# A four-layer graph network on one core: the second layer from its neighbour sums to its experts as one block, and edge records read back in pieces

## The chip, the core and the metric

The kernel runs on one core of one Trainium2 chip. A core has five engines with queues of their own: PE (TensorE, matrix products; its weight loads are listed as PEld), DVE (VectorE), ACT (ScalarE), POOL (GpSimd) and SP (SyncE, which here only issues transfers and waits). Each works its list strictly in order, and they meet through semaphores. Sixteen DMA engines move data between the memory and the on-chip SBUF. The metric is the time of one execution in microseconds (us); lower is better. All numbers are float32.

## The reference, cut to what matters

There are N = 1024 nodes with 512 features, in 8 tiles of 128 nodes, and E = 17408 directed edges. Four layers run in turn, each a message-passing step and a feed-forward step, each with a layer norm ahead of it and added to x. The second layer is the one that is rearranged:

```python
x = x + _L1_gnn_ref(_layernorm(x), edge_index, edge_type_4, edge_weight, ...)
x = x + _L1_ffn_ref(_layernorm(x)[None], L1_ffn_gate_w, ...)[0]

# _L1_gnn_ref, four relations r
for r in range(4):
    w_r = jnp.where(edge_type == r, edge_weight, 0.0)
    total_msg = total_msg + (xs @ W_rel[r] + b_rel[r]) * w_r[:, None]
agg = jax.ops.segment_sum(total_msg, dst) / jnp.maximum(deg, 1.0)[:, None]
h = x @ W_self + b_self + agg
x1 = _layer_norm(x + h, ln1_g, ln1_b)
ffn = gelu(x1 @ W_ffn1 + b_ffn1) @ W_ffn2 + b_ffn2       # 512 -> 1024 -> 512
return _layer_norm(x1 + ffn, ln2_g, ln2_b)

# _L1_ffn_ref: 8 experts of 512 -> 32 -> 512, the best two of each node, at most 160 nodes an expert
probs = softmax(x @ gate_w.T); topk_vals, topk_idx = top_k(probs, 2)
# a node's place in an expert's list is a running count over the nodes; places past 160 are dropped
out = sum over its two experts of weight * (gelu(x @ w1[e] + b1[e]) @ w2[e] + b2[e])
```

The first layer's messages are sums of rows of one node table over the edges; the last layer's message step is a mean over neighbours, a product with the lower half of a 1024 x 512 weight, a bias and a relu.

## The kernel before

A program is a row of stages. Each stage (class `Stage`, L61) takes its buffers and semaphores, runs one block in which each engine has its own list, and ends with a barrier of all engines and the clearing of its semaphores. So nothing of a stage starts before the last engine of the one before it is done.

**First layer.** `prepare` (from L255) sorts the edges into 144 chunks of 128, each of one destination tile. The records of the edges (8 numbers of 32 bytes in rows of 2080 bytes) are scattered to a table in memory, and the stage's last step on SP (L313, L314) reads the 18432 of them back into `rec_s` and waits. Then `aggregate` (L825, tag l0a) starts.

**`aggregate`** sums rows over edges, and is used three times (l0a, l1a in the second layer, l3a in the last). POOL casts the 144 columns of row numbers (L859) and issues one indirect gather of 128 rows per chunk (L863), up to 16 ahead. DVE builds a one-hot matrix per chunk (L879, L882), PE multiplies it with the gathered rows (L925), and DVE adds the product to the destination tile (L890). On DVE and PE the chunks run in a loop of 16 per turn (L894, L931). In l1a and l3a DVE first clears the sums (L871), and PE also makes a dense product for the 8 tiles, 4 ahead of the first chunk and 4 at half (L915); ACT copies each out of PSUM (L849).

**Second layer** (`layer1_messages`, `layer1_experts`). Stage l1n: layer norm and transposes of x (`norm`, L654), while SP loads the four relation weights, their biases, `w_self` and `b_self`; SP's list ends with a wait for all of them (L673). Stage l1t (`node_tables`, L765): 32 products of 128x512 by 512x512 (L799), a bias on DVE (L810), a store of each; POOL scatters edge records; then SP reads them back. Stage l1a: the sums, while SP loads the first weight of the two-layer network. Then seven stages end to end:

- l1u (`relation_update`): POOL adds `b_self` to x (L952); DVE divides by the degree and adds (L961, L966).
- l1p (`norm` with gain and shift): statistics, centring, gain half on POOL (L700) and half on DVE (L719), shift, transposes.
- l1m (`relation_mlp`): 16 hidden blocks of 4 products (L986) with a GELU each on ACT (L1002), then 8 output tiles of 8 products (L994), bias and residual on DVE (L1009, L1011).
- l1q (`norm` with gain and shift, added to X, L726), l1r (`norm`, transposes).
- cg (`capacity_gates`): 32 products of 8 columns for the scores (L1106), then a chain on DVE (L1134 to L1164) with counts on PE in it, transposes of the gates (L1114) and a copy (L1168).
- l1x (`expert_mix`): 4 expert blocks (L1038) with a broadcast of the gates (L1035), GELU, product with the gates (L1062), then 8 output tiles (L1046, L1047) added to X (L1065).

The third layer begins with stage tn. **Last layer.** Stage l3u (`sage_update`, L1227) follows l3a: POOL adds the bias to the dense product (L1240) while DVE divides the sums by the degree (L1274); PE transposes them (L1249), ACT copies them, PE multiplies (L1256).

## Time and profile before

| | us |
|---|---|
| three runs | 2653.13, 2650.22, 2647.70 (median 2650.22) |
| the profiled execution, its own time | 2649.74 |
| its span from first to last instruction | 2648.0 |
| the second layer, from stage l1n to stage tn | 1182.6 to 1789.9 |
| of it, from the end of l1a's last sum to stage tn | 1514.4 to 1789.9 |
| PE / DVE / ACT / POOL busy over the span | 79% / 66% / 25% / 59% |
| granted TensorE clock, mean | 0.925 |

Busy shares are means over stages with different limits. What a step costs is read inside its stage: which wait ends last there. In the rows below a number in square brackets is the idle time ahead of an instruction and what released it; L numbers are lines of the kernel. TensorE's granted clock is a share of 2.4 GHz; its other level, 1.2 GHz, is 0.5.

### The profile page before, as it was taken

To read this page: it belongs to the slowest core of one execution; us is meant where nothing else is said; L and a number is where in the kernel's file an instruction comes from. 1 tells how busy PE (TensorE), PEld (TensorE's weight loads), DVE (VectorE), ACT (ScalarE), POOL (GpSimd) and SP (SyncE) were. 2 spreads that over 40 slices of the span, in tenths; PEclk is the share of its full clock that TensorE was granted. 3 is DMA by queue.
4 is the path that set the end of the run, shared out by engine and by line. 5 is a ranking of instruction groups with operands and counts; after the bars stand their busy time and mean duration, and the time that the engine had idled before them with its cause. 6 is when DMAs were issued, how large, how long until landed. Compare 5 with 4: busy or idle time off the path is not lost. (4 is left out here: it accounts for less than half of the span.)

```text
span 2648.0 us, 23901 instructions
## 1 busy us (share of the span) xinstructions
PE 2085.0 (79%) x5190; PEld 892.6 (34%) x5190; DVE 1742.0 (66%) x4493; ACT 656.6 (25%) x1801; POOL 1562.5 (59%) x1563
## 2 busy tenths in 40 slices
PE   6986887877887879768999759485878777588975
PEld 3442223333433334334333224233222224233232
DVE  7765774588788887761176741526999992466853
ACT  3540001222222222220000010104777773010000
POOL 5774776677777777766677710004888870047720
PEclk9998999998989899998999979678999998799987
DMA  5556664499999999983277600005666640057711
GB/s 190 210 210 164 210 210 136 159 400 398 406 398 397 398 398 402 402 342 119 78 222 210 202 13 0 17 7 181 212 217 223 216 144 17 0 181 210 210 39 52
DMA packets 184319, 542.87 MB, mean 205 GB/s; under 512 B 47132, under 2 KB 49648, under 8 KB 179392
## 3 DMA queue, kind: packets, MB, share of 16 engines
q0 software_dynamic: 136080, 459.45, 48.9%
q1 hardware_dynamic: 48128, 82.20, 9.5%
q8 instruction: 38, 0.62, 0.1%
q14 instruction: 73, 0.60, 0.1%
HBM read 485.86 MB, written 55.69 MB: 205 GB/s over the span
## 5 line engine op out<-in xcount | busy, mean ns | idle before, releaser
L1563 POOL DMA_INDIRECT m0g_rows<-in_L_ffn_w_rows,m_memory x512 | 510.2, 997 | 167.4 <-issue 108.0
L1513 PE MATMUL m_out<-m0g_rows,m_diag 128*128 128x512 f32 x1024 | 494.3, 634 | 126.4 <-ACT m_diag L1463 126.3
L1657 DVE SCALAR_TENSOR_TENSOR m0g_rows<-XL,m0g_rows 128x512 f32<-128x512 f32 x512 | 336.0, 689 | 92.1 <-DMA m0g_rows<-in_L_ffn_w_rows,m_memory 89.5
L1513 PEld LDWEIGHTS m_out<-m0g_rows,m_diag 128*128 128x128 f32 x1024 | 198.6, 201 | 382.2 <-issue 205.1
L1463 ACT ACTIVATE m_diag<-ident,m_value 128x128 f32<-128x128 f32 x512 | 163.6, 390 | 493.8 <-DVE m_value L1663 493.8
L1856 PE MATMUL t_part<-t_mess,t_hot 128*128 128x512 f32 x288 | 159.4, 635 | 85.8 <-DVE t_mess L1901 68.4
L925 PE MATMUL l0a_part<-l0a_rows,l0a_hot 128*128 128x512 f32 x288 | 154.8, 634 | 48.0 <-DMA l0a_rows<-rows,l0a_at 42.9
L1795 POOL DMA_INDIRECT t_rows<-rows,t_at x144 | 165.2, 1147 | 29.6 <-issue 20.8
L1882 DVE TENSOR_TENSOR tg_total<-tg_total,t_part 128x1024 f32 x144 | 174.3, 1210 | 10.0 <-issue 6.9
L642 POOL DMA_INDIRECT by_dst<-loose_d,slot x136 | 133.2, 979 | 76.7 <-issue 40.2
L339 POOL DMA_INDIRECT by_src<-pre_ring,slot x136 | 133.9, 984 | 59.1 <-issue 39.6
L863 POOL DMA_INDIRECT l3a_rows<-rows,l3a_at x144 | 140.0, 973 | 43.9 <-PE l3a_part L925 27.7
L863 POOL DMA_INDIRECT l1a_rows<-rows,l1a_at x144 | 140.0, 972 | 44.0 <-PE l1a_part L925 25.6
L1836 ACT ACTIVATE t_mess<-t_mess,rec_s 128x128 f32<-128x128 f32 x432 | 142.0, 391 | 83.9 <-DVE t_mess L1869 83.9
L863 POOL DMA_INDIRECT l0a_rows<-rows,l0a_at x144 | 136.5, 948 | 44.0 <-PE l0a_part L925 33.5
L925 PE MATMUL l3a_part<-l3a_rows,l3a_hot 128*128 128x512 f32 x288 | 145.4, 619 | 16.8 <-DMA l3a_rows<-rows,l3a_at 12.2
L1805 POOL TENSOR_TENSOR t_mess<-t_rows,t_fil 128x384 f32<-128x384 f32 x144 | 145.4, 1010 | 21.6 <-DVE t_dots L1894 19.3
L925 PE MATMUL l1a_part<-l1a_rows,l1a_hot 128*128 128x512 f32 x288 | 143.3, 617 | 16.7 <-DMA l1a_rows<-rows,l1a_at 10.9
L1857 PE MATMUL t_part<-t_mess,t_hot 128*128 128x512 f32 x288 | 148.1, 596 | 0.0
L1827 ACT ACTIVATE t_dots<-t_rows,rec_s 128x128 f32<-128x128 f32 x432 | 139.8, 386 | 12.7 <-DMA t_rows<-rows,t_at 12.7
L420 PE MATMUL pre_fps<-pre_wf,pre_hid 128*128 128x512 f32 x272 | 127.3, 612 | 18.7 <-DVE pre_ring L576 18.1
L890 DVE TENSOR_TENSOR l3g_agg<-l3g_agg,l3a_part 128x512 f32 x144 | 99.1, 688 | 46.2 <-PE l3a_part L925 43.8
(394 smaller groups left out, 3067.0 us busy)
## 6 DMA issues: line engine op xcount, KB each, us to landing
t_fil<-by_src SPq DMA_DIRECT2D x36, 1040.0 KB, 5.8
m0g_rows<-in_L_ffn_w_rows,m_memory POOLq DMA_INDIRECT x512, 6.3
rows<-l1t_row SPq DMA_DIRECT2D x32, 256.0 KB, 2.0
l1w_w<-in_L_gnn_W_rel SPq DMA_DIRECT2D x4, 1024.0 KB, 9.7
l1h_w<-in_L_gnn_W_ffn SPq DMA_DIRECT2D x2, 2048.0 KB, 7.3
l0a_rows<-rows,l0a_at POOLq DMA_INDIRECT x144, 3.6
l1a_rows<-rows,l1a_at POOLq DMA_INDIRECT x144, 3.7
t_rows<-rows,t_at POOLq DMA_INDIRECT x144, 4.0
```

Source lines behind the costliest of these rows:

```text
L863: pool.indirect_dma_start(rows[q % DEEP][:], None, table, bass.IndirectOffsetOnAxis(ap=at[:, q:q + 1], axis=0))\
L925: pe.matmul(part[j % LEAD][:], hot[j][:], rows[j][:], start=True, stop=True)\
L1463: act.mul(diag[slot][:], c.ident[:], value[slot // PART][:, k:k + 1]).then_inc(spread, 1)
L1513: pe.matmul(out[u][:], diag[slot][:], rows[:, slot, D:2 * D], start=h == 0 and k == 0, stop=h == HEADS - 1 and k == TOPK - 1).then_inc(use ...
L1563: pool.indirect_dma_start(rows[:, slot, :], None, a["L0_ffn_w_rows"], bass.IndirectOffsetOnAxis(ap=memory[T % 2][:, h * TOPK + k:h * TOPK ...
L1657: last = dve.scalar_tensor_tensor(out=rows[:, first + k, 0:D], in0=c.XL[:, T, :], scalar=1.0, in1=rows[:, first + k, 0:D], op0=ALU.mult, o ...
L1795: pool.indirect_dma_start(rows[q % RING][:], None, c.rows[0:N, :], bass.IndirectOffsetOnAxis(ap=at[:, q:q + 1], axis=0))\
L1805: pool.tensor_tensor(mess[k][:, VB:VB + 3 * P].rearrange("p (a f) -> p a f", a=3), rows[q % RING][:, P:4 * P].rearrange("p (a f) -> p a f" ...
L1836: last = act.mul(mess[k][:, VA + d * P:VA + (d + 1) * P], mess[k][:, Q:Q + P], c.rec_s[:, q, S_U + d:S_U + d + 1])
L1856: pe.matmul(part[k][:, 0:D], hot[k][:], mess[k][:, P:P + D], start=True, stop=True)
L1857: pe.matmul(part[k][:, D:2 * D], hot[k][:], mess[k][:, P + D:P + 2 * D], start=True, stop=True)\
L1882: dve.tensor_tensor(there, there, part[q % MADE][:], ALU.add).then_inc(added, 1)
```

## The change

- Reading back `rec_s` leaves `prepare` and moves into l0a, in four pieces of 16, 32, 48 and 48 columns, each with a semaphore. POOL and DVE wait for a piece when they come to its first chunk, and POOL casts row numbers piece by piece, in all three aggregates by the same code (one piece where there is no list).
- The loops of `aggregate` on DVE and PE are written out, all 144 chunks. A dense product stands ahead of every 16th chunk; DVE evicts it 8 chunks later with an addition: of the bias in l3a, of x + `b_self` in l1a, where DVE makes x + `b_self` itself. ACT no longer takes part.
- `node_tables` waits for each relation's weight by itself; the norm stage only issues the loads (14 in place of 10, the gains and shifts of both norms among them). Stage l1w has semaphores and so a barrier of its own.
- l1u to l1x become one stage, `relation_tail`, with its weights loaded at its start. The two halves of the nodes are pipelined, the norms run tile by tile on DVE, transposes stand between PE's products, the scores are made with the gate weight as the stationary operand (8 products of 512 columns and 8 small transposes), and the expert blocks stand between the scores and the gates.
- `sage_update` loses POOL's bias.

```diff
-                sp.dma_start(c.rec_s[:], c.by_src.rearrange("(p c) f -> p c f", p=P)[:, :, 0:RS]).then_inc(reloaded, 16)
-                sp.wait_ge(reloaded, 16)
 ...
+                if begun:
+                    for there, source, sem in begun:
+                        sp.dma_start(there, source).then_inc(sem, 16)
 ...
+                others[0].finish(sp, others[1])
 ...
+                    if t == 0:
+                        pe.wait_ge(loaded[r], 32)
 ...
+                def _(sp):
+                    for k, first in enumerate(edges_of[:-1]):
+                        sp.dma_start(rec[:, first:edges_of[k + 1], :], pieces[0][:, first:edges_of[k + 1], :])\
+                            .then_inc(refilled[k], 16)
+                    for sem in refilled:
+                        sp.wait_ge(sem, 16)
 ...
                 for q in range(CH):
+                    if q in starts:
+                        if pieces:
+                            pool.wait_ge(refilled[starts[q]], 16)
+                        end = edges_of[starts[q] + 1]
+                        pool.tensor_copy(at[:, q:end], rec[:, q:end, index]).then_inc(placed, 1)
+                        pool.wait_ge(placed, starts[q] + 1)
 ...
+                def evict(t):
+                    dve.wait_ge(dense_made, t + 1)
 ...
+                    dve.tensor_tensor(dense[1][:, t, :], dense_out[t % 2][:], addend, ALU.add).then_inc(dense_kept, 1)
+
+                for chunk in range(CH):
+                    if dense and len(dense) > 3 and chunk % RUN == 0 and chunk // RUN < NT:
+                        there = dense[3][:, chunk // RUN, :]
+                        dve.tensor_tensor(there, there, dense[2][:], ALU.add).then_inc(shifted, 1)
+                    if dense and chunk % RUN == RUN // 2 and chunk // RUN < NT:
+                        evict(chunk // RUN)
+                    if chunk % KNOWN == 0:
 ...
-                    with pe.Fori(*((0, LOOPS // 2), (LOOPS // 2, LOOPS))[part_of]) as i:
-                        sums(i)
 ...
+                for chunk in range(CH):
+                    if dense and chunk % RUN == 0 and chunk // RUN < NT:
+                        product(chunk // RUN)
 ...
+                mlp.start(sp, mlp_in)
+                lower.start(sp, lower_in)
+                expert.start(sp, expert_in)
+                mlp.finish(sp, mlp_in)
+                lower.finish(sp, lower_in)
+                expert.finish(sp, expert_in)
 ...
+                for t in range(HALF):
+                    transposes(t, normed, t)
+                pe.wait_ge(mlp_in, 16 * len(mlp.loads))
+                pe.wait_ge(taken, HALF)
+                for i in range(HC):
+                    hidden(i)
+                    if HC - HALF <= i + 1 < HC:
+                        transposes(i + 1, normed, i + 1)
+                pe.wait_ge(taken, NT)
+                for i in range(HC, 2 * HC):
+                    hidden(i)
+                pe.wait_ge(active, 2 * HC)
+                pe.wait_ge(lower_in, 16 * len(lower.loads))
+                for t in range(NT):
+                    if t >= 2:
+                        pe.wait_ge(read, t - 1)
                     for h in range(HC):
-                        last = pe.matmul(down[t % 4][:], hid[:, h, t * P:(t + 1) * P], w2[:, h, :],
+                        last = pe.matmul(down[t % 2][:], hid[:, h, t * P:(t + 1) * P], w2[:, h, :],
                                          start=h == 0, stop=h == HC - 1)
                     last.then_inc(downed, 1)
+                    if t >= 2:
+                        transposes(t - 2, centred, NT + t - 2)
+                pe.wait_ge(expert_in, 16 * len(expert.loads))
+                pe.wait_ge(taken, NT + HALF)
+                gate_scores(0)
+                transposes(NT - 2, centred, 2 * NT - 2)
+                expert_hidden(0)
+                pe.wait_ge(read, NT)
+                list_scores(0)
+                transposes(NT - 1, centred, 2 * NT - 1)
+                expert_hidden(1)
+                pe.wait_ge(taken, 2 * NT)
+                gate_scores(1)
+                expert_hidden(2)
+                list_scores(1)
+                expert_hidden(3)
+                pe.wait_ge(chosen, 1)
+                pe.matmul(counts[:, 0:NT * NE], c.before[:], flat(picked), start=True, stop=True)
+                pe.matmul(counts[:, NT * NE:2 * NT * NE], c.ones[:], flat(picked), start=True, stop=True)\
+                    .then_inc(counted, 1)
+                pe.wait_ge(gates, 1)
+                for n in range(2):
+                    for t in range(n * HALF, (n + 1) * HALF):
+                        last = pe.transpose(scored_t[n][0:NE, t % HALF * P:(t % HALF + 1) * P], gate[:, t, :], c.ident[:])
+                    last.then_inc(gated_t, 1)
+                for i, (h, n) in enumerate(ework):
+                    pe.wait_ge(gates_ok, n + 1)
+                    pe.wait_ge(eactive, i + 1)
+                    pe.matmul(eup[i][:], c.spread[:, h * P:(h + 1) * P], gate_t[:, n * D:(n + 1) * D],
+                              start=True, stop=True).then_inc(widened, 1)
+                for t in range(NT):
+                    pe.wait_ge(gated, 2 * (t // HALF + 1))
+                    if t >= 4:
+                        pe.wait_ge(added, t - 3)
+                    for h in range(2):
+                        pe.matmul(edown[t % 4][:], ehid[:, h, t * P:(t + 1) * P], e2[:, h, :], start=h == 0, stop=False)
+                    pe.matmul(edown[t % 4][:], gate_t[:, t * P:(t + 1) * P], eb2[:], start=False, stop=True)\
+                        .then_inc(edowned, 1)
 
 ...
+                for n in range(2):
+                    act.wait_ge(moment, HALF * (n + 1))
+                    act.activation(dev[:, 0, n * HALF:(n + 1) * HALF], mv[:, 0, n * HALF:(n + 1) * HALF, 1], ACT.Sqrt,
+                                   bias=c.eps[:]).then_inc(rooted, 1)
+                    if n == 0:
+                        for t in range(HALF):
+                            take(t, t)
+                for i in range(HC):
+                    gelu(i)
+                    if HC - HALF <= i + 1 < HC:
+                        take(i + 1, i + 1)
 ...
+                for t in range(NT):
+                    act.wait_ge(moment2, t + 1)
+                    act.activation(dev[:, 1, t:t + 1], mv[:, 1, t, 1:2], ACT.Sqrt, bias=c.eps[:]).then_inc(rooted2, 1)
+                    if t >= 2:
+                        take(t - 2, NT + t - 2)
+                    if t == NT - 1:
+                        keep_scores(0)
+                        take(NT - 2, 2 * NT - 2)
+                    act.wait_ge(moment3, t + 1)
+                    act.activation(dev[:, 2, t:t + 1], mv[:, 2, t, 1:2], ACT.Sqrt, bias=c.eps[:]).then_inc(rooted3, 1)
+                take(NT - 1, 2 * NT - 1)
+                keep_scores(1)
+                act.wait_ge(lowered, 1)
+                act.activation(probs[:], probs[:], ACT.Exp).then_inc(raised, 1)
+                for i, (h, n) in enumerate(ework):
 ...
+                for t in range(HALF + 1):
+                    mix(t)
+                half(0)
+                for t in range(HALF + 1, NT):
+                    mix(t)
+                half(1)
 ...
+                for t in range(NT):
+                    dve.wait_ge(turned, t + 1)
+                    dve.tensor_tensor(c.XL[:, t, :], c.XL[:, t, :], b2[:], ALU.add)
+                    last = dve.tensor_tensor(c.X[:, t, :], c.X[:, t, :], gains[:, 1, 1, :], ALU.add)
 ...
+                for t in range(NT + 1):
+                    if t < NT:
+                        dve.wait_ge(downed, t + 1)
+                        dve.tensor_tensor(mixed[:, t, :], down[t % 2][:], c.XL[:, t, :], ALU.add).then_inc(read, 1)
+                        dve.wait_ge(read, t + 1)
+                        moments(1, t, mixed[:, t, :], moment2)
+                    if t >= 1:
+                        finish(t - 1)
+                    if t < NT:
+                        dve.wait_ge(rooted2, t + 1)
+                        dve.reciprocal(rdev[:, 1, t:t + 1], dev[:, 1, t:t + 1])
+                        link(dve.scalar_tensor_tensor(out=mixed[:, t, :], in0=mixed[:, t, :], scalar=mv[:, 1, t, 0:1],
+                                                      in1=gains[:, 1, 0, :], op0=ALU.subtract, op1=ALU.mult))
+                        link(dve.scalar_tensor_tensor(out=c.X[:, t, :], in0=mixed[:, t, :], scalar=rdev[:, 1, t:t + 1],
+                                                      in1=c.X[:, t, :], op0=ALU.mult, op1=ALU.add))
+                        moments(2, t, c.X[:, t, :], moment3)
 ...
+                dve.wait_ge(listed, 2)
 ...
+                for n in range(2):
+                    dve.wait_ge(gated_t, n + 1)
+                    dve.tensor_copy(gate_t[:, n * D:(n + 1) * D], scored_t[n][0:NE, :]).then_inc(gates_ok, 1)
+                for i, (h, n) in enumerate(ework):
+                    dve.wait_ge(widened, i + 1)
+                    part = ehid[:, h, n * D:(n + 1) * D]
+                    dve.tensor_tensor(part, part, eup[i][:], ALU.mult).then_inc(gated, 1)
+                for t in range(NT):
+                    dve.wait_ge(edowned, t + 1)
+                    dve.tensor_tensor(c.X[:, t, :], c.X[:, t, :], edown[t % 4][:], ALU.add).then_inc(added, 1)
 ...
-            @block.gpsimd
-            def _(pool):
-                for t in range(NT):
-                    pool.tensor_tensor(own[:, t, :], own[:, t, :], bias[:], ALU.add).then_inc(shifted, 1)
 ...
-                    dve.wait_ge(shifted, t + 1)
 ...
+    aggregate(nc, c, "l0a", 0, c.rec_s, S_OTHER, S_LO, S_W, c.rows[0:N, :], c.X[:],
+              pieces=(c.by_src.rearrange("(p c) f -> p c f", p=P)[:, :, 0:RS], (0, DEEP, 3 * DEEP, 6 * DEEP, CH)))
 ...
+                for r in range(4):
+                    begun.append((w[:, r], by_rows(a["L1_gnn_W_rel"][r]), loaded[r]))
 ...
+                begun += [(there, source, own_in) for there, source in own.loads]
+                scatter = Scatter(c, 1, c.loose_d, c.by_dst)
+                norm(nc, c, "l1n", c.X, c.XL, turned=c.XLT, scatter=(scatter, BY_DST["norm1"]), begun=begun)
+                node_tables(nc, c, "l1t", w, bias, loaded, (own, own_in), c.rows, (scatter, BY_DST["tables"]), c.rec_d)
+            aggregate(nc, c, "l1a", 1, c.rec_d, D_TYPED, D_LO, D_W, c.rows, agg, clear=True,
+                      dense=(w_self, mixed, b_self, c.XL))
 ...
+                  dense=(w, own, bias))
```

## Rows read from the trace of the kernel before

**Rows 1.** The page: engines; a DMA queue; l1a's gathers (busy, mean | idle, releaser).
```profile
PE 2085.0 (79%) x5190; PEld 892.6 (34%) x5190; DVE 1742.0 (66%) x4493; ACT 656.6 (25%) x1801; POOL 1562.5 (59%) x1563
...
q8 instruction: 38, 0.62, 0.1%
...
L863 POOL DMA_INDIRECT l1a_rows<-rows,l1a_at x144 | 140.0, 972 | 44.0 <-PE l1a_part L925 25.6
```

**Rows 2.** Waits of POOL in l0a, 241 to 430: us in total, times, longest.
```profile
POOL l0a_rows L863 <- PE l0a_part L925: 33.5, 110, 0.3
```

**Rows 3.** Timeline, 225 to 249, start of l0a: start us, us, instruction.
```profile
228.21 0.62 SPq L313 DMA_DIRECT2D rec_s<-by_src  x1
241.96 0.43 POOL L859 CAST l0a_at<-rec_s 128x144 int32<-128x144 f32 x1 [24.18 <-ACTq L843]
...
242.82 1.09 POOL L863 DMA_INDIRECT l0a_rows<-rows,l0a_at  x1 [0.42 <-POOL l0a_at L859]
```

**Rows 4.** DMA issues, 226 to 262 and 1180 to 1345: KB, us to landing.
```profile
rec_s<-by_src SPq DMA_DIRECT2D x1, 576.0 KB, 12.7
rows<-pre_row SPq DMA_DIRECT2D x1, 256.0 KB, 2.0
...
l1g_b_self<-in_L_gnn_b_self SPq DMA_DIRECT2D x1, 256.0 KB, 13.4
```

**Rows 5.** Timeline, 1180 to 1212: from l1n to l1t.
```profile
1195.71 1.18 ACT L735 COPY l1g_xlt<-l1n_turn 128x512 f32<-128x512 f32 x2 [0.21 <-PE l1n_turn L746]
1205.64 0.50 PEld L799 LDWEIGHTS l1t_out<-l1w_w,l1g_xlt 128*128 128x128 f32 x2 [9.61 <-issue]
```

**Rows 6.** Timeline, 1505 to 1563 (first row) and 1716 to 1830.
```profile
1515.42 1.27 DVE L956 TENSOR_SCALAR l1u_rdeg<-degree 128x8 f32<-128x8 f32 x1 [1.00 <-PEq L74]
...
1729.41 0.23 DVE L1134 TENSOR_REDUCE cg_top<-cg_logits 128x8 f32<-128x64 f32 x1 [18.16 <-PE cg_logits L1106]
...
1736.89 1.87 PE L1114 MATMUL cg_turn<-ident,cg_gate 128*8 128x128 f32 x8 [2.02 <-DVE cg_gate L1164]
...
1740.78 2.04 PE L1035 MATMUL l1x_wide<-l1f_gate_t,spread 8*128 8x512 f32 x2 [2.02 <-PEq L74]
...
1764.73 1.99 PE L1046 MATMUL l1x_up<-l1f_w,l1x_hid 128*128 128x512 f32 x4 [1.50 <-DVE l1x_hid L1062]
...
1789.93 4.85 DVE L705 BATCH_NORM_STATS2 tn_stats<-X 128x6 f32<-128x512 f32 x8 [0.69 <-PEq L74]
...
1801.67 1.16 PE L746 MATMUL tn_turn<-ident,XL 128*128 128x128 f32 x8 [0.24 <-ACT th_xlt L735]
```

**Rows 7.** Groups by line and form, whole span (busy, mean ns | idle, releaser).
```profile
L986 PE MATMUL l1m_up<-l1g_xlt,l1h_w 128*128 128x512 f32 x128 | 56.9, 608 | 1.4 <-PEq L74 1.4
L994 PE MATMUL l1m_down<-l1h_w,l1m_hid 128*128 128x512 f32 x128 | 55.2, 593 | 0.8 <-ACT l1m_hid L1002 0.8
...
L746 PE MATMUL l3n_turn<-ident,XL 128*128 128x128 f32 x32 | 7.1, 402 | 8.0 <-DVE XL L713 8.0
...
L1281 DVE SCALAR_TENSOR_TENSOR X<-l3g_agg,X 128x512 f32<-128x512 f32 x8 | 5.5, 692 | 0.3
```

**Rows 8.** Timeline, 1310 to 1350: the first gather of l1a.
```profile
1324.80 4.58 POOL L863 DMA_INDIRECT l1a_rows<-rows,l1a_at  x1 [0.39 <-POOL l1a_at L859]
1324.97 3.47 DVE L871 MEMSET l1g_agg<- 128x4096 f32 x1 [6.83 <-issue]
```

**Rows 9.** Windows: us, busy (instructions) of PE, PEld, DVE, ACT, POOL, clock, DMA, GB/s.
```profile
1560.00:1564.00 4.00, 3.90 (x5) 1.63 (x6) 0.00 (x0) 1.28 (x1) 0.00 (x0) 0.57 0.00 0
1564.00:1617.00 53.00, 52.97 (x124) 23.23 (x122) 0.00 (x0) 10.30 (x15) 0.00 (x0) 1.00 0.00 0
...
1741.00:1749.00 8.00, 8.00 (x10) 2.75 (x10) 0.00 (x0) 1.02 (x1) 0.00 (x0) 0.54 0.00 0
```

**Rows 10.** Timeline, 2520 to 2590: stage l3u.
```profile
2533.68 10.05 DVE L1274 TENSOR_SCALAR l3g_agg<-l3g_agg,l3u_rdeg 128x512 f32<-128x512 f32 x8
...
2545.15 28.56 PE L1256 MATMUL l3u_out<-l3g_w,l3u_agg_t 128*128 128x512 f32 x64
```

474 lines of the change are left out of this document (233 added, 241 removed).

## The prediction

> **What bounds the kernel now.** The page comes first, and it misleads: PE is busy for 79% of the span and DVE for 66% [rows 1], but stage by stage the limit changes, so I read each stage that the change touches by what its last wait is.
>
> In the three aggregates the limit is POOL. A gather of l1a takes 0.972 us and has 44.0/144 = 0.305 us of idle ahead of it [rows 1]; in l0a the 110 gaps put down to PE sum to 33.5 us and the longest is 0.3 [rows 2]. That is the fixed gap between two gathers, not a wait: POOL issues a chunk every 1.25 to 1.28 us and never stands. PE and DVE need about 0.9 us each for a chunk (PE's 0.86 is worked out below). So nothing that only speeds PE or DVE there will move the end.
>
> At the start of l0a every engine waits for the read-back: SP issues it at 228.21, it lands 12.7 us later, and POOL's cast follows at 241.96, the first gather at 242.82 [rows 3, 4]. At the start of l1t PE sits idle for 9.61 us: the norm's last copy ends at 1196.89, but SP still waits for `b_self`, which lands 13.4 us after its issue [rows 4, 5].
>
> From l1u to l1x, one engine works while the others wait. The stretch goes from 1515.42 to the first statistic of tn at 1789.93: 274.5 us [rows 6]. In it PE has 56.9 us of hidden products and 55.2 us of output products [rows 7], and the expert blocks; the remainder is norms on DVE and POOL, the gate chain and seven barriers. This is where the gain must be.
>
> **The change part by part**, against the profiled execution's own time of 2649.74 us (0.48 below the median of the three runs).
>
> *Read-back in pieces.* The first piece is 2048 of the 18432 records. The fixed part of a transfer is at most 2.0 us (a plain 256 KB store [rows 4]), so (12.7 - 2.0)/9 + 2.0 = 3.2 us. SP leaves `prepare` at 228.2, a stage change of about 1.0 us follows (the idle of 1.00 ahead of L956 [rows 6]), the piece lands at 232.4 and POOL, which needs 0.9 us from its cast to its first gather [rows 3], starts at 233.3 in place of 242.82: 9.5 us. POOL pays three more casts, in order with its gathers: at most 0.43 + 0.42 each [rows 3], at least 0.3 each; never below nothing, as they stand in its queue. I take 0.67, so 2.0, as the smaller casts are shorter but the semaphore's trip is not. Later pieces are needed 20 us and more after the first gather, when all are in. **Gain 7.5** (6.5 to 8.5).
>
> *l1n to l1t.* The norm no longer waits for its loads. A stage change takes 0.7 to 1.0 us (idle ahead of L705 and L956 [rows 6]), so PE can start at 1197.65 in place of 1205.64 [rows 5]. The first relation's weight, issued first, is in by then: all loads together, 6.5 MB, took from 1183 to about 1204.5. SP has 14 issues where it had 10, and a full queue may hold them: the last four carry 1 MB, at that rate 3.4 us, and the barrier waits for SP's last issue. I put that at nothing, since the last old issue began at about 1191 (1204.5 - 13.4), some 6 us ahead of the last copy; without this cover it costs up to 2. The new semaphores of l1w add an exit, 0.3 to 1.0 us, taken as 0.5. **Gain 7.5** (5 to 8).
>
> *Aggregates.* Dense products every 16 chunks: PE needs 16 x 0.86 + 3.45 = 17.2 us for a run that POOL paces at 20, so POOL hides it. DVE gets one eviction (0.69) and in l1a one addition more per run: 16 x 0.9 + 1.4 = 15.8, also under 20. The written-out loops change no pace that binds. **Zero** (from -3.6 to +5.5; the end of the second is below). l1a's first gather takes 4.58 us, and the clearing of the sums runs inside it [rows 8]; it stays, and the 3.6 us above a usual gather go only if the 2 MB load, which leaves this stage, was the cause.
>
> *The tail.* I lay PE's new list out from DVE's first instruction (0).
> - Head. DVE works without POOL: instructions of 512 columns at 0.69 (L1281 [rows 7]) follow each other every 0.61 (8 in 4.85 [rows 6]), chained ones every 0.73. Five mixes of 1.5 make 8.0, eight operations of the first half make normalised tiles at 10.2 to 13.2; a tile's four transposes at the low clock take 7.1/8 = 0.9 [rows 7] and a copy 0.6: PE starts its products at 15.3. The first weight, 2 MB, needs 7 us at the rate above.
> - Hidden products 56.9, with the slow start in it (clock 0.57 for 4 us, then 1.00 [rows 9]); four transpose groups at 1.16/2 = 0.6 [rows 6] make 2.4; the last GELU 0.8 [rows 7].
> - Output products 55.2, six groups 3.5. DVE's chain per tile, seven operations of 0.7 and small ones, is 5.0 us against PE's 7.5, so it hides.
> - Scores: 8 products at 55.2/64 = 0.86 make 6.9; expert blocks 16 x 0.86 = 13.8; two groups 1.2; eight small transposes 1.4 (8 took 1.87 at the low clock [rows 6]). Sum so far 157.4.
> - The gate chain starts one expert block earlier, at 154.0. It took 7.5 from L1134 to the gates (1729.41 to 1736.89), so 161.5. Half the transposes and half the copy are enough to go on: 1.8 of the 3.9 to 1740.78 [rows 6], so 163.3.
> - Four broadcasts at the low clock, 2.04 each (1.1 at the high one) [rows 6]: 8.2, as PE has then been nearly idle for 6 us and after a like pause ran at 0.54 for 8 us [rows 9]. Output tiles as before, 1764.73 to the end, 24.5; stage change 0.7.
>
> Together 157.4 - 3.4 + 7.5 + 1.8 + 8.2 + 24.5 + 0.7 = 196.7 against 274.5. **Gain 77.8** (66 to 82).
>
> *l3u.* POOL's additions ran beside DVE's eight divisions, which took 10.05 us from 2533.68 [rows 10]; alone such an operation takes 0.5 to 0.7, and the scalar one ahead of them about 1 us less than beside POOL (1.27, as L956 [rows 6]). So DVE starts at 2532.6, PE's transposes, 7.1 us [rows 7], become the limit from 2533.2, and products start at 2540.3 in place of 2545.15 [rows 10]. **Gain 4.7** (3 to 5).
>
> The sum is 7.5 + 7.5 + 0 + 77.8 + 4.7 = 97.5, so 2649.74 - 97.5 = 2552.2; with the 0.48 between this run and the median, 2553.
>
> **A rule against the change.** Row: during the clearing POOL's first gather stands until 0.95 us after DVE's memset ends (1328.44 to 1329.38 [rows 8]). The Trainium skill (SBUF — State Buffer, section SBUF: two separate sides) says that DVE and GpSimd hold a shared port pair as an exclusive lock, so that a POOL-issued DMA can't write its descriptors during some DVE operations. The row agrees for a memset; no row shows it for an addition. By this rule the eight new additions of two SBUF tensors in l1a would each stop POOL.
>
> **The rivals.**
> 1. *The additions stop POOL,* as the memset stopped a gather [rows 8]. Eight in l1a, each up to 0.69 us, on POOL's path: 5.5, so 2558. It decides if gathers beside them are longer than 0.97. Against it: the other DVE additions run beside POOL's gathers, and these stay at 0.97.
> 2. *PE stays at the low clock in the tail.* Before, the wide products kept 1.00 once up [rows 9]; now transposes and short waits stand between them. If half of the hidden products run at 1.2 GHz that costs 28/2 to 28 us, and if the last tiles do, up to 24. One such stretch: 2553 + 20 = 2573. It decides if the clock between 20 and 75 us of the tail is under 0.95.
> 3. *The pieces or the norm's release give nothing.* The gathers share the DMA engines with the remaining pieces, or SP's full queue holds the norm's barrier: 7.5 to 10 lost, 2561 to 2563. It decides if the first gather is later than 238, or PE's first product of l1t later than 1203 less the gain ahead of it.
> 4. *Slower.* The written-out loops of DVE and PE must be fetched; if a chunk then takes longer than POOL's 1.28 us, the fetch paces all three aggregates. PE and DVE have 0.3 us of slack a chunk, so 97.5/432 = 0.23 beyond it, 0.5 us per chunk, turns the sign; 0.7 would give 2553 + 432 x 0.4 = 2726. Against it: one of the two like instruction queues moved 0.62 MB in 38 packets, 0.1% of the DMA time, for a program mostly written out already [rows 1].
>
> Beside the fourth: the Trainium skill (Runtime: NRT & Kernel Launch, section Instruction fetch mechanics) holds the opposite, that straight code is fetched ahead and a taken branch stalls. By it the loops' end would gain; no row shows a stall at either, so the sum has none.
>
> **How the numbers follow.** Forecast as laid out, 2544 to 2560: 0.62. Additions 0.07, clock 0.14, pieces or release 0.13, slower 0.02; 0.02 for a gain beyond 106. Predicted 2553. The range reaches from 2543 (tail at 82, first gather freed, a fast restart) to 2574 (the clock rival) and leaves out under 2 in 10. A difference of 0.2%, 5.3 us, is about what a measurement of this kernel tells from none. All but the fourth rival are faster: faster 0.97, within 0.2% 0.01, slower 0.02.
>
> **What would show it.** l0a's first gather near 233; PE's first product of l1t within 1 us of the norm's last copy; POOL's idle in the three aggregates still 0.30 a gather; the tail 197 us long, with PE's products starting 15 us in, the clock at 1.00 from 20 to 155, and a low stretch around the gates; products of l3u starting 7 us after the first division. Wrong would be a POOL that waits in an aggregate, or PE idle inside the output tiles for DVE's norms: then the 5.0 against 7.5 has failed.

## The result: 96 us less, four fifths of it in the tail

| | before | after |
|---|---|---|
| median (runs) | 2650.43 us (2647.70 to 2653.13, 4 runs) | 2554.18 us (2552.70 to 2557.86, 4 runs) |
| profiled execution: own time, span, mean clock | 2649.74, 2648.0, 0.925 | 2552.70, 2551.0, 0.940 |
| ratio after / before | | 0.9639, 95% interval 0.9625 to 0.9654 |

The prediction was 2553 us, with 2543 to 2574 as its range. First the page of after: the engines, both instruction queues, the three groups of gathers.

```profile
PE 2069.1 (81%) x5150; PEld 880.4 (35%) x5150; DVE 1730.1 (68%) x4515; ACT 650.9 (26%) x1802; POOL 1531.4 (60%) x1542
...
q8 instruction: 44, 0.72, 0.1%
q14 instruction: 83, 0.68, 0.1%
...
L862 POOL DMA_INDIRECT l1a_rows<-rows,l1a_at x144 | 141.3, 982 | 44.0 <-PE l1a_part L932 24.1
L862 POOL DMA_INDIRECT l3a_rows<-rows,l3a_at x144 | 140.0, 972 | 43.9 <-PE l3a_part L932 22.9
L862 POOL DMA_INDIRECT l0a_rows<-rows,l0a_at x144 | 137.5, 955 | 44.0 <-PE l0a_part L932 29.6
```

Against [rows 1]: the 44.0 us of idle between l1a's gathers is unchanged, so POOL still sets the pace of the aggregates, and with the written-out loops the first instruction queue moved six packets more (44 for 38) and the second ten (83 for 73 on the page of before). PE's work is 16 us less, although the span is 97 us shorter: what went away was waiting.

Where it went away, from the first instruction of each stage to that of the next, in the two profiled executions:

| stretch | before | after | gained | predicted |
|---|---|---|---|---|
| start to the end of l0a's last addition | 429.09 | 420.30 | 8.79 | 7.5 |
| to l1n's first statistic (first layer's memory) | 753.52 | 752.64 | 0.88 | 0 |
| to PE's first product of l1t | 23.06 | 17.19 | 5.87 | 8.0 |
| to POOL's cast in l1a | 118.30 | 119.59 | -1.29 | -0.5 |
| to DVE's first instruction of the tail (l1a) | 191.45 | 192.64 | -1.19 | 0 |
| to tn's first statistic (the tail) | 274.51 | 197.20 | 77.31 | 77.8 |
| to POOL's cast in l3a | 551.04 | 550.56 | 0.48 | 0 |
| to DVE's first instruction of l3u (l3a) | 191.17 | 191.29 | -0.12 | 0 |
| to PE's first product of l3u | 13.01 | 6.15 | 6.86 | 4.7 |
| to the end | 102.85 | 103.44 | -0.59 | 0 |
| sum | 2648.0 | 2551.0 | 97.0 | 97.5 |

The second row has no part of the change in it; in the runs below it lies between 752.6 and 756.8, so a microsecond there is chance.

The timeline of after (start, us, instruction, [idle ahead of it]) where the starts moved: l0a, l1n to l1t, l1a, l3u.

```profile
231.31 0.20 POOL L859 CAST l0a_at<-rec_s 128x16 int32<-128x16 f32 x1 [14.31 <-DMA rec_s<-by_src]
232.07 1.02 POOL L862 DMA_INDIRECT l0a_rows<-rows,l0a_at  x1 [0.56 <-POOL l0a_at L859]
...
251.02 0.95 POOL L862 DMA_INDIRECT l0a_rows<-rows,l0a_at  x1 [0.30 <-issue]
251.97 0.25 POOL L859 CAST l0a_at<-rec_s 128x32 int32<-128x32 f32 x1
252.49 0.97 POOL L862 DMA_INDIRECT l0a_rows<-rows,l0a_at  x1 [0.27 <-POOL l0a_at L859]
...
1183.05 0.97 POOL L641 DMA_INDIRECT by_dst<-loose_d,slot  x1 [0.30 <-issue]
1186.59 0.59 ACT L737 COPY l1g_xlt<-l1n_turn 128x512 f32<-128x512 f32 x1 [0.21 <-PE l1n_turn L748]
1187.76 0.70 SPq L682 DMA_DIRECT2D l1g_gains<-in_L_gnn_ln_b  x1
1190.13 6.19 PE L791 MATMUL l1t_out<-l1g_big,l1g_xlt 128*128 128x512 f32 x8 [3.58 <-PEq L75]
...
1310.55 4.59 POOL L862 DMA_INDIRECT l1a_rows<-rows,l1a_at  x1 [0.39 <-POOL l1a_at L859]
1310.73 3.47 DVE L870 MEMSET l1g_big<- 128x4096 f32 x1 [7.24 <-issue]
...
2441.85 3.26 DVE L1432 TENSOR_SCALAR l3g_agg<-l3g_agg,l3u_rdeg 128x512 f32<-128x512 f32 x8
2442.39 1.09 PE L1407 MATMUL l3u_turn<-ident,l3g_agg 128*128 128x128 f32 x8 [2.54 <-DVE l3g_agg L1432]
...
2447.56 27.63 PE L1414 MATMUL l3u_out<-l3g_w,l3u_agg_t 128*128 128x512 f32 x64
```

Against [rows 3]: the first piece is in 2.85 us after its issue at 228.46, and the first gather moves from 242.82 to 232.07. A cast between two gathers lengthens their distance from 1.26 to 1.47 us. Against [rows 5], whose 9.61 us is the idle of the weight loads: PE's own idle ahead of l1t's first product falls from 9.40 us, in the line below from the kernel before, to 3.58 us, but the product starts 2.95 us after the norm's last copy (1187.18), not within one. Against [rows 8]: the first gather of l1a still stands beside the memset. Against [rows 10]: DVE's eight divisions take 3.26 us in place of 10.05.

```profile
1205.67 6.61 PE L799 MATMUL l1t_out<-l1w_w,l1g_xlt 128*128 128x512 f32 x11 [9.40 <-PEq L74]
```

The tail of after in windows (us, busy time and instructions of PE, PEld, DVE, ACT, POOL, clock, DMA share, GB/s), to be held against [rows 9]:

```profile
1502.36:1518.43 16.07, 4.20 (x17) 3.03 (x17) 15.55 (x30) 2.64 (x5) 0.00 (x0) 0.61 0.95 331
1518.43:1522.40 3.97, 3.97 (x5) 1.82 (x6) 3.43 (x9) 1.28 (x2) 0.00 (x0) 0.50 0.16 57
1522.40:1577.60 55.20, 55.17 (x140) 24.78 (x138) 14.63 (x24) 12.52 (x20) 0.00 (x0) 1.00 0.00 0
1577.60:1636.00 58.40, 57.65 (x152) 26.69 (x152) 31.30 (x69) 8.46 (x21) 0.00 (x0) 1.00 0.00 1
1636.00:1656.50 20.50, 20.50 (x61) 7.50 (x60) 5.47 (x15) 4.89 (x10) 0.00 (x0) 1.00 0.00 0
1656.50:1664.00 7.50, 4.31 (x16) 2.06 (x15) 5.56 (x44) 3.64 (x5) 0.00 (x0) 0.92 0.00 1
1664.00:1672.00 8.00, 8.00 (x14) 2.77 (x12) 3.42 (x5) 0.00 (x0) 0.00 (x0) 0.50 0.00 0
1672.00:1676.00 4.00, 4.00 (x6) 1.46 (x6) 0.69 (x1) 0.00 (x0) 0.00 (x0) 0.50 0.00 0
1676.00:1700.00 24.00, 21.96 (x44) 6.99 (x43) 5.95 (x9) 0.48 (x1) 0.00 (x0) 0.99 0.00 1
```

From 1518.43 to 1656.50 PE is never without work for longer than the last GELU: 57.65 of 58.40 us in the output products, while DVE spends 31.30 us on additions and norms beside them. The low clock is where the prediction put it, around the gates, and lasts into the first output tile. The points of the layout, in us from DVE's first instruction at 1502.36:

| | predicted | measured |
|---|---|---|
| PE's first hidden product | 15.3 | 16.07 |
| first output product | 75.4 | 75.99 |
| output products and six transpose groups done | 134.1 | 133.75 |
| gate chain starts | 154.0 | 153.28 |
| gates ready, transposes start | 161.5 | 160.72 |
| first broadcast | 163.3 | 162.52 |
| first output tile of the experts | 171.5 | 169.64 |
| next stage | 196.7 | 197.20 |

And the same 77.3 us by what was before and is after: to PE's first hidden product 44.68 to 16.07 (28.6 gained); to the last output product 112.85 to 117.31 (4.5 lost to the transposes between them); from there to the gate chain 56.46 to 19.90 (36.6 gained, with three expert blocks done in it and the fourth begun); the chain 7.48 to 7.44; from the gates to the expert tiles 27.84 to 8.92 (18.9); from there to the next stage 25.20 to 27.56 (2.4 lost to the low clock).

### The profile page after: what moved, and what is told of

Its sections match the earlier page's. It is cut to its first block and busy times, and to the rows that moved or that the text cites. A ratio compares the mean times of both kernels' runs of the same rounds, so it can differ in the third digit from the quotient of the medians.

```text
span 2551.0 us, 21907 instructions
## 1 busy us (share of the span) xinstructions
PE 2069.1 (81%) x5150; PEld 880.4 (35%) x5150; DVE 1730.1 (68%) x4515; ACT 650.9 (26%) x1802; POOL 1531.4 (60%) x1542
```

## The experiments

Theory: each part gains what its stage's last wait gave, and the tail gains because the norms lie beside PE's products. Rivals: the additions in l1a hold POOL; the pieces, the norm's release or the early start of the tail are hidden by something else. Every kernel is the changed one with the edit shown, cut to what matters. Ratios are to the kernel before on the same chip; a time without a range is of a single execution.

**The read-back in one piece.**

```diff
-              pieces=(c.by_src.rearrange("(p c) f -> p c f", p=P)[:, :, 0:RS], (0, DEEP, 3 * DEEP, 6 * DEEP, CH)))
+              pieces=(c.by_src.rearrange("(p c) f -> p c f", p=P)[:, :, 0:RS], (0, CH)))
```

> The changed kernel with the records read back in one piece. Theory (the first piece frees POOL): the transfer takes the 12.7 us it took before, so the first gather of l0a begins at about 228.5 + 12.7 + 0.8 = 242.0 in place of 232.1; POOL is spared three casts of some 0.65 each, so l0a ends 8 us later and the time is about 2554 + 8 = 2562. Rival (the gain of l0a came from its written-out loops, or the records' arrival is not what POOL waits for): the first gather may move, but l0a ends within 2 us of where it ends now, time 2552 to 2556.

Measured: 2565.61 us (2561.56 to 2568.35), ratio 0.9666 (0.9650 to 0.9682). The first gather of the profiled execution:

```profile
242.47 1.00 POOL L862 DMA_INDIRECT l0a_rows<-rows,l0a_at  x1 [0.33 <-POOL l0a_at L859]
```

It starts 10.40 us later, and l0a's last addition ends at 429.74 in place of 420.30: 9.4 us. So the pieces carry the gain of l0a, and the three extra casts take back at most the remaining 1.0 us, where 2.0 was predicted.

**The gains loaded in l1a.**

```diff
-            own = Weights(h)
+            own, later = Weights(h), Weights(h)
...
-                    own.load(gains[:, n, k, :], a[f"L1_gnn_ln{n + 1}_{kind}"].partition_broadcast(P))
+                    later.load(gains[:, n, k, :], a[f"L1_gnn_ln{n + 1}_{kind}"].partition_broadcast(P))
...
-            aggregate(nc, c, "l1a", 1, c.rec_d, D_TYPED, D_LO, D_W, c.rows, agg, clear=True,
+            aggregate(nc, c, "l1a", 1, c.rec_d, D_TYPED, D_LO, D_W, c.rows, agg, clear=True, ahead=later,
```

> The changed kernel with the four transfers of the two norms' gains and shifts issued in stage l1a, not in l1n. Theory (SP's queue of 14 issues holds the end of l1n): SP's last issue of l1n then ends at about 1184.0, ahead of the last copy at 1187.2, and PE's first product of l1t starts 1.2 us after that copy in place of 2.95 us: 1.5 to 1.8 us gained. Rival (what ends l1n is the stage exit or the arrival of the first weight): the product still starts about 2.9 us after the last copy, nothing gained.

Measured: 2552.64 us.

```profile
1186.92 1.22 ACT L737 COPY l1g_xlt<-l1n_turn 128x512 f32<-128x512 f32 x2 [0.18 <-PE l1n_turn L748]
...
1191.14 24.25 PE L791 MATMUL l1t_out<-l1g_big,l1g_xlt 128*128 128x512 f32 x52 [3.62 <-PEq L75]
```

PE's first product comes 3.0 us after the last copy (1188.14 to 1191.14), as in the changed kernel: the theory fell, SP alone doesn't hold the end of l1n. What is left on a queue there is POOL's: its last scatter of records is issued at 1183.05 in the changed kernel, and the view of its line in l1n tells when scatters land:

```profile
DMA to landing us min/median/max: 6.0/6.0/6.5
```

So the last one lands at about 1189.1, 1.0 us ahead of PE's first product. That gave the next run.

**Four of the eight scatters moved on to l1t, the gains in l1a.**

```diff
-BY_DST = {"norm0": (0, 8), "queries": (8, 46), "norm1": (46, 54), "tables": (54, EP)}
+BY_DST = {"norm0": (0, 8), "queries": (8, 46), "norm1": (46, 50), "tables": (50, EP)}
```

> The changed kernel with the gains loaded in l1a (as in the earlier run, which gained nothing between l1n and l1t) and four of POOL's eight record scatters of l1n moved to l1t. Theory (two things hold the end of l1n, SP's issues and, a little later, POOL's last scatter, which lands 5.6 to 6.0 us after its issue beside the weights): POOL's last scatter then lands at about 10 us into the stage, ahead of the last copy at 14, and PE's first product of l1t starts 1.0 to 1.3 us after that copy in place of 2.95; the 86 scatters of l1t at 1.27 take 109 of its 113 us and stay hidden. Rival (the stage exit itself, or the arrival of the first weight): the product still starts 2.6 us or more after the copy.

Measured: 2549.02 us, and in the timeline

```profile
1185.72 1.13 ACT L737 COPY l1g_xlt<-l1n_turn 128x512 f32<-128x512 f32 x2 [0.27 <-PE l1n_turn L748]
1187.94 8.29 PE L791 MATMUL l1t_out<-l1g_big,l1g_xlt 128*128 128x512 f32 x15 [1.72 <-PEq L75]
```

The product starts 1.09 us after the last copy, and l1n to l1t takes 15.07 in place of 17.19 us. The stage's end waited for POOL's transfers. Other executions agree: in the ten with all eight scatters in l1n the product starts 2.4 to 4.0 us after the last copy, whether the gains were moved or not; in the three with four scatters moved, 1.09 each time. With SP's last issue ending at 1188.46 in the changed kernel, moving the scatters alone would by estimate give 0.6 us; that was not tried.

**The additions moved to l1t**, from `aggregate` into `node_tables`.

```diff
-                    if dense and len(dense) > 3 and chunk % RUN == 0 and chunk // RUN < NT:
-                        there = dense[3][:, chunk // RUN, :]
-                        dve.tensor_tensor(there, there, dense[2][:], ALU.add).then_inc(shifted, 1)
...
+                    if r == 2:
+                        if t == 0:
+                            dve.wait_ge(others[1], 16 * len(others[0].loads))
+                        dve.tensor_tensor(c.XL[:, t, :], c.XL[:, t, :], shift[:], ALU.add)
```

> The changed kernel with the eight additions of x and the own bias moved from l1a into l1t, where DVE is idle 2.7 us of every 3.4. Theory of the first rival on record, as the trace bears it out in small (the additions hold POOL): the gathers of l1a after the first lose what sets them above those of the kernel before, and l1a from POOL's cast to DVE's last addition takes 190.5 in place of 191.9 us, 1.4 gained. Other reading (the 10 ns a gather are the written-out stream's or chance): l1a still takes 191.5 or more.

Measured: 2554.45 us; l1a from POOL's cast to DVE's last addition 191.95 us against 191.92. The seven executions with the additions and the memset in l1a, the changed kernel's among them, take 191.3 to 192.1, so the additions cost less than this spread of 0.7 us, where the first rival had up to 5.5. (In the runs below with ACT's clearing l1a takes 188.0 and 188.1 without the additions, 188.4 and 188.6 with them: half a microsecond, from two executions each.) Most of the 1.4 us that l1a lost have another cause.

**The sums cleared by ACT.**

```diff
-                if clear:
-                    dve.memset(flat, 0.0).then_inc(added, LEAD)
+                def _(act):
+                    for t in range(NT):
+                        act.mul(total[:, t, :], c.X[:, t, :], 0.0).then_inc(cleared, 1)
+                    act.wait_ge(cleared, NT)
+                    act.sem_inc(added, LEAD)
```

> The changed kernel with the sums of l1a and l3a cleared by ACT (eight products of x with zero) in place of DVE's memset, at the same place in the stage. Theory A (DVE's memset holds POOL's first gather): the first gather of each takes about 1.0 us in place of 4.6, both aggregates end 3.6 us earlier, time about 2554 - 7.2 = 2547. Theory B (the first gather of a stage is long because of the dense products or the transfers that run then, whatever DVE does): the first gather still takes over 4 us, time 2553 to 2556.

Measured: 2548.81 us (2546.07 to 2555.11), ratio 0.9611 (0.9595 to 0.9627).

```profile
1311.00 4.27 ACT L870 ACTIVATE l1g_big<-X 128x512 f32<-128x512 f32 x8 [121.81 <-PEq L75]
...
1311.82 1.08 POOL L862 DMA_INDIRECT l1a_rows<-rows,l1a_at  x1 [0.39 <-POOL l1a_at L859]
...
2247.64 0.99 POOL L862 DMA_INDIRECT l3a_rows<-rows,l3a_at  x1 [0.36 <-POOL l3a_at L859]
```

The dense products and the casts are where they were; only the memset is gone from DVE, and the first gathers fall from 4.59 and 4.62 to 1.08 and 0.99 us. l1a and l3a end 3.4 us earlier each (188.56 and 187.13 from cast to last addition, against 191.92 and 190.57). Theory A holds.

**The memset behind the first one-hot matrices.**

```diff
+                for j in range(LEAD):
+                    one_hot(j)
                 if clear:
                     dve.memset(flat, 0.0).then_inc(added, LEAD)
```

> The changed kernel with DVE's memset of the sums put behind its first four one-hot matrices, so that it starts some 1.2 us into the first gather. Theory A (any gather that runs beside this memset stands until it ends): the first gather ends when the memset starts or soon after, and the gather beside the memset takes over 4 us; each aggregate gains at most 1.3 us. Theory B (only the first gather of a stage can be held, since the third layer has a memset of twice the size beside gathers of 0.95 us): the first gather takes 1.0 to 1.5, the next ones 0.95 to 1.0, each aggregate ends 3.4 us earlier as with ACT's clearing, the profiled time is some 7 us less.

Measured: 2557.58 us.

```profile
1311.26 1.08 POOL L862 DMA_INDIRECT l1a_rows<-rows,l1a_at  x1 [0.39 <-POOL l1a_at L859]
1312.52 3.47 DVE L891 MEMSET l1g_big<- 128x4096 f32 x1 [0.80 <-issue]
1312.64 4.74 POOL L862 DMA_INDIRECT l1a_rows<-rows,l1a_at  x1 [0.30 <-issue]
```

The stall moves with the memset to the second gather: it isn't the first gather of a stage that is slow, it is the one beside this memset. l1a takes 192.35 us, nothing gained. The tail, whose instructions are those of the changed kernel, took 202.3 us in this execution in place of 197.2: the clock stayed low for longer in it, 23.9 us in place of 13.7, added up over windows of 1 us (a window from the gates into the expert tiles):

```profile
1667.00:1685.00 18.00, 18.00 (x21) 5.69 (x20) 3.68 (x6) 0.00 (x0) 0.00 (x0) 0.50 0.00 0
```

**The two later norms behind the output products**, on PE and then on DVE.

```diff
-                    if t >= 2:
-                        transposes(t - 2, centred, NT + t - 2)
+                for t in range(NT - 2):
+                    transposes(t, centred, NT + t)
...
+                for t in range(NT):
+                    dve.wait_ge(downed, t + 1)
+                    dve.tensor_tensor(mixed[:, t, :], down[t % 2][:], c.XL[:, t, :], ALU.add).then_inc(read, 1)
```

> The changed kernel with the second and third norm of the tail put behind the last output tile: DVE only adds each tile to its row while PE makes the products, and the statistics, gains and centring of all eight tiles follow. Theory (the tail's gain rests on norms that lie beside the products): PE finishes its output products some 3.6 us earlier (no transposes between them), then waits; eight tiles at about 4.2 us end the last centring at about 1632 + 34 = 1666 in place of 1641.9, so the tail grows by 20 to 26 us. Rival (the gain came from the barriers and POOL's share that fell away, and DVE's chain is short): the tail grows by less than 8 us.

Measured: 2578.02 us; the tail runs from 1503.14 to 1724.61, 221.5 us against 197.2: 24.3 more, inside the 20 to 26. Of the 36.6 us gained between the last output product and the gate chain, about two thirds are these norms.

**PE's start held until all eight tiles are normalised** (ACT's first copies move with it).

```diff
+                pe.wait_ge(normed, NT)
                 for t in range(HALF):
                     transposes(t, normed, t)
...
-                    if n == 0:
+                    if n == 1:
                         for t in range(HALF):
                             take(t, t)
```

> The changed kernel with PE's transposes of the tail held until all eight tiles are normalised. Theory (the halves give PE its early start): DVE's last normalised tile ends 24.7 us into the tail, four transpose groups and a copy follow, so PE's products start at about 29.3 in place of 16.1 and the tail is 13 us longer. Rival (the start is set by the arrival of the first weight, not by DVE): the weight is in by 16, so a start much before 29 would speak for it, with the tail 0 to 5 us longer.

Measured: 2565.51 us, tail 215.7 us, 18.5 more.

```profile
1529.40 2.05 PE L1025 MATMUL l1m_bank<-l1g_xlt,l1m_w 128*128 128x512 f32 x2 [0.77 <-ACT l1g_xlt L1113]
...
1675.00:1697.00 22.00, 22.00 (x29) 7.39 (x27) 5.48 (x8) 0.00 (x0) 0.00 (x0) 0.50 0.00 0
```

The products start 29.32 us into the tail, as the theory has it, 13.25 later than in the changed kernel. The other 5.3 us stand in the second row, a window of the same run: around the gates and in the expert tiles the clock is 0.50 for the whole 22 us (23.9 in all), where the changed kernel has 13.7. The run with the late memset shows the same 23.9 us and a tail 5.1 us longer with the changed kernel's own tail, so this part isn't put down to the edit.

**Two expert blocks inside the gate chain.** PE's list after the output products, in the new order (on ACT, both copies of the scores and the load of the table for the exponential follow the last transposes):

```diff
+                expert_hidden(0)
                 transposes(NT - 2, centred, 2 * NT - 2)
+                expert_hidden(1)
                 transposes(NT - 1, centred, 2 * NT - 1)
+                gate_scores(0)
...
                 gate_scores(1)
...
+                list_scores(0)
                 list_scores(1)
+                expert_hidden(2)
+                expert_hidden(3, range(0, 1))
                 pe.wait_ge(chosen, 1)
...
+                expert_hidden(3, range(1, DC))
                 pe.wait_ge(gates, 1)
```

> The changed kernel with PE's list after the output products put in another order: two expert blocks first, then all scores, and the last two expert blocks inside the gate chain (one of them split around the counts). Theory (PE's pause of some 4.5 us in the chain is what sends the clock to 1.2 GHz): the chain starts about 3 us earlier, the clock stays at 1.00 through the broadcasts, the eight transposes take 1.1 in place of 1.9, the broadcasts 4.4 in place of 7.2 and the first output tile 3.0 in place of 5.3; the tail is 8 to 10 us shorter and the time about 2545. Rival (the clock falls at the small products themselves, whatever fills the pause): broadcasts still take about 7 us, and only the 3 us of the earlier start are gained, 2551.

Measured: 2546.58 us (2538.95 to 2549.20), ratio 0.9619 (0.9604 to 0.9634). The profiled execution was the fastest, 2538.95:

```profile
1657.95 3.69 PE L1099 MATMUL l1m_bank<-l1m_gate_t,spread 8*128 8x512 f32 x8 [0.33 <-DVE l1m_gate_t L1273]
...
1655.00:1661.00 6.00, 5.67 (x20) 2.53 (x19) 4.04 (x12) 0.69 (x1) 0.00 (x0) 1.00 0.01 1
1661.00:1684.00 23.00, 23.00 (x48) 7.47 (x46) 6.01 (x9) 0.00 (x0) 0.00 (x0) 1.00 0.00 1
```

In it the broadcasts take 3.69 us in place of 7.19, the clock is 1.00 to the end, and the tail 187.2 us: 10.0 gained. But the other three took 2546.4 to 2549.2, and of these no profile was kept. The next runs show why that may be.

**All together**, as steps: the gains, the additions, ACT's clearing and the order in one kernel; the same with the scatters and two idle products of 128x512 between the gate transposes (below); and the scatters without idle products, additions left in l1a.

```diff
+                    if n == 0:
+                        for k in range(2):
+                            pe.matmul(bank[1][:], c.ident[:], c.X[:, k, :], start=True, stop=True)
```

> The changed kernel with four edits together: gains loaded in l1a, the additions moved to l1t, the sums cleared by ACT, and the expert blocks in the gate chain. If each theory holds and they add up: 1.6 + 1.4 + 7.2 + 9 = 19 us, time about 2535. If the clear and the order give nothing: 2551.

> All edits together (gains in l1a, scatters moved, additions in l1t, sums cleared by ACT, expert blocks in the gate chain), and two idle products of 128x512 between the two groups of gate transposes, their results unused. Theory (a pause of PE near the gates lets the clock fall in some runs): the clock stays at 1.00 through the broadcasts and the tail takes 187 us; against the changed kernel 7 + 2 + 10 = 19 us less, time about 2535. Rival (the clock's fall does not hang on these pauses): it falls as in the run of all edits, tail 191 us, time about 2539.

> All edits together without the two idle products, and with the additions of x and the own bias left in l1a. Theory: l1a as long as with the additions moved; the clock may stay or fall for some 7 us at the broadcasts, so the tail takes 187 to 191 us, and the time is 2535 to 2539. If the idle products cost more than they hold, this one is the faster by up to 1 us.

| | time, us | ratio (95%) | tail, us | l1n to l1t | l1a, l3a |
|---|---|---|---|---|---|
| four edits | 2538.83 (2534.49 to 2542.57) | 0.9581 (0.9568 to 0.9594) | 191.3 | 17.26 | 187.96, 186.76 |
| with scatters and idle products | 2537.65 (2537.34 to 2541.08) | 0.9587 (0.9572 to 0.9602) | 190.3 | 15.32 | 188.06, 186.85 |
| with scatters, without them | 2536.46 (2535.25 to 2537.87) | 0.9575 (0.9560 to 0.9589) | 190.4 | 14.86 | 188.42, 186.60 |

Each of the three has the same order on PE around the gates, and in each the clock fell there. One window of each, four edits first:

```profile
1662.00:1669.00 7.00, 7.00 (x10) 2.20 (x9) 2.09 (x4) 0.00 (x0) 0.00 (x0) 0.54 0.00 0
...
1660.00:1664.00 4.00, 4.00 (x6) 1.15 (x4) 1.23 (x2) 0.00 (x0) 0.00 (x0) 0.58 0.00 0
...
1661.00:1668.00 7.00, 7.00 (x9) 1.86 (x7) 0.69 (x1) 0.00 (x0) 0.00 (x0) 0.52 0.00 0
```

With the blocks in the chain the low stretch is 0 to 7 us in place of 14 to 24, and PE's pauses in the fastest execution are 0.33 us each. The theory that a pause brings the clock down is only half borne out: a shorter pause goes with a shorter stretch, but with nearly the same list of PE it came or didn't. Whether the idle products shortened it can't be told from one profile each. What decides stays open.

How much of a tail is the clock can be estimated. The broadcasts take 7.19 us at 0.50 and 3.69 at 1.00, so about half of the time at 0.50 is lost. In seven profiled executions the tail has the changed kernel's instructions; it takes 196.2 to 202.3 us, with 13.7 us at 0.50 in five, 17.3 and 23.9 in the others. Less half of that, all seven come to 189.3 to 190.7. The run with PE's start held comes to 203.8, so its edit costs 13 to 14 us; the four with the new order come to 186.9 to 188.6, so the order by itself gains 2 to 3 us, and the rest of its gain is the shorter low stretch.

The four edits gained about 15 us against the changed kernel, by the ratios (0.9639 to 0.9581), where 19 was expected: the gains and the additions, 3.0 of the 19, gave next to nothing by themselves, and the clock fell after all. The last kernel has the lowest time, some 17 us below the changed one (0.9639 to 0.9575), but the intervals of all three overlap.

## Why the prediction held, step by step

The sum came within 0.5 us of the profiled execution, closer than its terms. In the order of the table the stretches are off by 1.3, 0.9, -2.1, -0.8, -1.2, -0.5, 0.5, -0.1, 2.2 and -0.6 us, and that these cancel is luck; that none is over 2.2 is not, but for the clock, which is named below.

- **l0a.** 8.8 for 7.5. The arrival was right (3.2 predicted, 2.85 measured). The casts were the mis-sized term: priced at 0.67 from a cast of 144 columns and its wait [rows 3], while a cast between two gathers costs 0.2 to 0.3 (1.47 from gather to gather for 1.26): the cast of 0.25 and the 0.27 behind it stand in place of the gap of 0.30 that is there anyway. Some 0.8 came from `prepare` itself, which ended earlier in this execution, and a pace 7 ns a gather slower took 1.0 back.
- **l1n to l1t.** 5.9 for 8.0. The step that failed is "PE can start at 1197.65": it counted one stage change behind the norm's last copy and, of the queues that the released norm ends on, SP's alone. POOL's scatters end on it too, and land 6.0 us after their issue beside the weights, where those in l1t take 2.1. Before, the wait for `b_self` had covered them. The runs with the gains and the scatters moved show it. SP's four added issues, which the sum put at nothing, also outlast the last copy: they end at 1188.46, 1.3 us after it, and only POOL's later landing hides that.
- **l1t.** 1.3 lost for 0.5. The exit took 0.4 more, close to the 0.5 of the forecast; the other 0.9 is PE's 256 products, 112.6 us for 111.8, with one step more at the low clock at their start (0.50, 0.50, 0.73 in three windows of 2 us, against 0.50, 0.67, 1.00).
- **Aggregates.** Zero held for l3a (0.1). l1a lost 1.2, and the additions are not the cause of most of it. Its gathers take 982 ns for 972 and l0a's 955 for 948, l3a's 972 for 973. What l0a and l1a have and l3a lacks is the weight in the one-hot matrix; that this slows POOL by 7 to 10 ns a gather is argued, not shown.
- **The tail.** 77.3 for 77.8, and each point of the layout within 2 us. Two terms were off in opposite ways: the broadcasts ran 1.80 each where 2.04 was taken (7.2 for 8.2), and the low clock reached into the first output tile, 5.1 us for 3.0, which the layout had at full speed. DVE's chain per tile did hide: PE's 57.65 of 58.40.
- **l3u.** 6.9 for 4.7, and part of it is luck. PE's transposes became the limit, as laid out, but the 7.1 us taken for them is a row of a stage mostly at the low clock [rows 7], and in the profiled execution the clock is 1.00 through transposes and products (0.50 in the transposes before): products start 5.7 us after the first division (2441.85 to 2447.56). The twelve runs have the same l3u. In the thirteen executions it is 5.7 in five, 6.6 and 6.9 in two, and 7.4 or 7.5, the 7 of the forecast, in six, where the transposes run low, as in the run with the gains moved:

```profile
2441.43 7.07 PE L1407 MATMUL l3u_turn<-ident,l3g_agg 128*128 128x128 f32 x32 [2.55 <-DVE l3g_agg L1432]
```

  PE's pause ahead of them is the same 2.5 us in both, so the pause doesn't decide. At the low clock the stage gains 5.1; the other 1.7 of the 6.9 hang on the execution.
- **The rivals.** The additions: out. The clock between 20 and 75 us of the tail: 1.00, out. The pieces or the release giving nothing: 232.07 for the first gather, and 5.9 us, out, though the release gave less. The loops' fetch: POOL's idle ahead of its gathers is as before, out; nor does a row show the gain that the prediction took from the Trainium skill (Runtime: NRT & Kernel Launch, section Instruction fetch mechanics) for straight code. That section lets a taken branch stall only where its target lies outside the pages already fetched, a condition that the prediction left out.
- **The rule against the change.** The row of the memset was read rightly and the rule too widely. The runs show a gather standing beside DVE's memset and none standing beside an addition of two SBUF tensors. The Trainium skill (SBUF — State Buffer, section Who interferes with whom) lets a DVE instruction with two SBUF inputs contend with GpSimd's reads of SBUF alone, and no addition here held a gather; the same section exempts a DVE instruction with at most one SBUF input outside the two-port modes. It doesn't list a memset among the instructions with these modes for this chip, so that would exempt the memset, and the runs do not bear it out: 4.59 against 1.08 us, and the stall moved with the memset.

## What to carry to other kernels

A stage change that replaces barriers by a hand-laid list can be predicted to a few microseconds if the new list of the bounding engine is laid out instruction by instruction, each duration from a row at the clock that the engine will have there. Where the clock can differ between executions, one profile doesn't fix the row: several do. When a wait at a stage's end is removed, list what every queue still has in flight there, transfers of POOL among them: the next one is the new end, and two close ends must go together. Work of which PE has plenty belongs into the waits of a serial chain on another engine, and the clearing of a buffer on an engine beside which the one that paces the stage was not seen to wait (ACT here).

## What was not expected of the hardware

- A memset of 128x4096 on DVE holds the gather that POOL has begun beside it for the memset's whole 3.47 us, and the gather ends 0.9 to 1.4 us after it; beside the same clearing by ACT, 4.27 us, the gather takes 1.08. A memset of 128x8192 in the third layer has gathers of 0.95 us beside it (kernel before); what sets the two apart was not tried.

```profile
1818.23 6.88 DVE L1884 MEMSET tg_total<- 128x8192 f32 x1 [18.56 <-issue]
1818.47 0.95 POOL L1795 DMA_INDIRECT t_rows<-rows,t_at  x1 [0.30 <-issue]
```

- Scatters of POOL land 6.0 us after their issue while the weights are loading, 2.1 in the next stage, and in these runs the stage didn't end before they had, although no instruction of it waits for them.
- The low stretch of PE's clock around the gates lasted 0, 3, 7, 14, 17 and 24 us in different executions, the last three with the same instructions in the tail, and PE was busy nearly all through it.
